# GNN and MoE layers on one core: the edge pass over three gathered rows of batches, its one-hots in two buffers

## What was changed

- A step's work now belongs to batches further apart: the sums are those of `b`, the lookup and the weights of `b+1`, the tops and the counts of `b+2`, the spreading of maxima and the building of one-hots of `b+3`.
- TensorE's step begins with `sum_up(b)` and `look_up(b+1)`, and ends with `place_sums(b)`. `bring` is done some steps of code earlier, and in the same step as the counts.
- `src_hot` and `cell_hot` get two buffers each, so that their builders wait for `built` a batch further back.
- `slot_tops` moves from PSUM bank 4 to bank 6, beside `total`, so that `spread_tops` waits for `placed`; `ex` moves within bank 4.
- GpSimd waits for `looked` in the place of `brought`, both for batch `g-3`.
- The masks are split into parts that are made at different times; `look_ready` is raised before `gap` is computed, and `fade` waits for `gap_ready`.
- The main loops do one turn of four batches fewer, and seven batches follow as unrolled code in the place of three. The work ahead of the loops is in another order; SyncE's transfers follow the new order.

```diff
 def each_batch(eng, q, step):
 
-    with eng.Fori(0, BODIES) as k:
+    with eng.Fori(0, BODIES - 1) as k:
         for u in range(BUF):
-            step(*[Batch(q, k, u + n) for n in range(4)])
-    for u in range(TAIL):
-        step(*[Batch(q, BODIES, u + n) if u + n < TAIL else None for n in range(4)])
+            step(*[Batch(q, k, u + n) for n in range(6)])
+    for u in range(BUF + TAIL):
+        step(*[Batch(q, BODIES - 1, u + n) if u + n < BUF + TAIL else None for n in range(6)])
...
-        src_hot, cell_hot, rows_to = sb("src_hot", [128, CB, 128], BF16), sb("cell_hot", [128, CB, CELLS], BF16), sb("rows_to", [128, CB // 2, 128], BF16)
+        src_hot, cell_hot, rows_to = two("src_hot", [128, CB, 128], BF16), two("cell_hot", [128, CB, CELLS], BF16), sb("rows_to", [128, CB // 2, 128], BF16)
...
         cells = [ps[0:TP, 2 + z, 0:CELLS] for z in range(2)]
         look = ps[:, 4, 0:2 * HEADS * CB].rearrange("p (j a h) -> p j a h", j=CB, a=2)
-        slot_tops = ps[:, 4, 256:256 + 2 * HEADS]
-        acc, total = ps[:, 5, 0:RW], ps[:, 6, 0:RW]
+        ex = ps[:, 4, 256:256 + CB * HEADS].rearrange("p (j h) -> p j h", h=HEADS)
+        acc, total, slot_tops = ps[:, 5, 0:RW], ps[:, 6, 0:RW], ps[:, 6, 384:384 + 2 * HEADS]
         numbers, cfirstw = ps[:, 7, 0:CELLS], ps[:, 7, CELLS:CELLS + NBT]
-        ex = ps[:, 4, 384:384 + CB * HEADS].rearrange("p (j h) -> p j h", h=HEADS)
...
@@ -540,7 +539,7 @@
                     before = b - BUF if b >= BUF else max(range(u, NBT, BUF)) - NBT
                     pool.wait_ge(summed, OPEN + q * NBT + before + 1)
                     if b >= 2:
-                        pool.wait_ge(brought, OPEN + q * NBT + max(b - BUF + 2, 1))
+                        pool.wait_ge(looked, OPEN + q * NBT + max(b - BUF + 2, 1))
...
-                def step(b, nxt, after, later):
-                    bring(b)
-                    if nxt:
-                        spread_chunks(nxt)
-                    look_up(b)
-                    if after:
-                        count(after, 0)
-                        count(after, 1)
-                    if nxt:
-                        fold_chunks(nxt)
-                    if after:
-                        count(after, 2)
-                        count(after, 3)
+                spread_chunks(b1)
+                count(b1, 0)
+                count(b1, 1)
+                fold_chunks(b1)
+                count(b1, 2)
+                count(b1, 3)
+                bring(b1)
+                spread_chunks(b2)
+
+                def step(b, one, two, three, four, five):
                     sum_up(b)
+                    if one:
+                        look_up(one)
+                    if two:
+                        fold_chunks(two)
+                        count(two, 0)
+                        count(two, 1)
+                        bring(two)
+                    if three:
+                        spread_chunks(three)
+                    if two:
+                        count(two, 2)
+                        count(two, 3)
                     place_sums(b)
...
-                def step(b, nxt, after, later):
-                    if after:
-                        last_hots(after)
-                        lay(after, 0)
-                        lay(after, 1)
-                    weigh(b)
-                    if later:
-                        bring_rows(later)
-                        row_hots(later, 0)
-                    if after:
-                        lay(after, 2)
-                        lay(after, 3)
-                    if nxt:
-                        fade(nxt)
+
+                def step(b, one, two, three, four, five):
                     keep_sums(b)
-                    if after:
-                        copy_left(after)
-                    if later:
-                        row_hots(later, 1)
+                    if one:
+                        weigh(one)
+                    if three:
+                        copy_left(three)
+                    if two:
+                        lay(two, 0)
+                        lay(two, 1)
+                    if one:
+                        fade(one)
+                    if three:
+                        bring_rows(three)
+                        row_hots(three, 0)
+                        row_hots(three, 1)
+                        last_hots(three)
+                    if two:
+                        lay(two, 2)
+                        lay(two, 3)
...
+            def mark_own(b):
                 dve.wait_ge(crow_in[b.side], b.by_side())
-                dve.wait_ge(fo_ready, b.count(1))
-                first = column(cfirstw, b).broadcast_to([128, 128])
-                nc.vector.tensor_tensor(hot_w[b.side][:], crow[b.side][:], first, ALU.is_equal)
-                nc.vector.tensor_tensor(nrow[b.side][:], crow[b.side][:], first, ALU.not_equal).then_inc(near_ready, 1)
+                nc.vector.tensor_tensor(hot_w[b.side][:], crow[b.side][:], column(cfirstw, b).broadcast_to([128, 128]), ALU.is_equal).then_inc(own_ready, 1)
+
+            def mark_others(b):
+                dve.wait_ge(crow_in[b.side], b.by_side())
+                nc.vector.tensor_tensor(nrow[b.side][:], crow[b.side][:], column(cfirstw, b).broadcast_to([128, 128]), ALU.not_equal).then_inc(near_ready, 1)
 
             def cell_hots(b, k):
-                dve.wait_ge(built, b.quarter(k - UNITS))
+                dve.wait_ge(built, b.quarter(k - 2 * UNITS))
                 at = b.i * CB + k * UC
                 now = s.hots[:, 0, at:at + UC] if isinstance(at, int) else s.hots[:, 0, bass.ds(at, UC)]
...
+            def mark_sums(b):
+                dve.wait_ge(summed, b.count(2))
+                nc.vector.tensor_tensor(blocks[b.side], bc(columns(drel, b), 2, W8), bc(numbers[:, 0:W8], 1, CB), ALU.is_equal)
...
             def spread_tops(b):
                 dve.wait_ge(brought, b.count())
+                dve.wait_ge(placed, b.count(2))
                 nc.vector.tensor_tensor(spots[b.side][:], bc(slot_tops, 1, CB), bc(of_chunk[:], 2, 2 * HEADS), ALU.mult).then_inc(spots_ready, 1)
 
...
-            def merge(b, nxt):
+            def merge(b):
                 dve.wait_ge(st_in, b.count() * 16 - 16 * OPEN)
-                dve.wait_ge(fo_ready, (nxt or b).count())
+                dve.wait_ge(fo_ready, b.count())
...
-                def step(b, nxt, after, later):
-                    if after:
-                        cell_hots(after, 0)
-                    spread_tops(b)
-                    if nxt:
-                        mask_batch(nxt)
-                    if after:
-                        cell_hots(after, 1)
-                    if nxt:
-                        chunk_tops(nxt)
-                    arguments(b)
-                    if after:
-                        cell_hots(after, 2)
-                    messages(b)
-                    if nxt:
-                        batch_tops(nxt)
-                    if after:
-                        mask_chunks(after)
-                    merge(b, nxt)
-
-                each_batch(dve, q, step)
+                mark_own(b2)
+                mark_others(b2)
+                mask_batch(b2)
+                for k in range(UNITS - 1):
+                    cell_hots(b2, k)
+                mark_others(b3)
+                batch_tops(b1)
+
+                def window(was, b, one, two, three, four):
+                    if one:
+                        spread_tops(one)
+                    if two:
+                        chunk_tops(two)
+                    if was:
+                        merge(was)
+                    if one:
+                        arguments(one)
+                    if two:
+                        batch_tops(two)
+                    if one:
+                        mark_places(one)
+                        messages(one)
+                    if three:
+                        mark_own(three)
+                        mask_batch(three)
+                        for k in range(UNITS - 1):
+                            cell_hots(three, k)
+                    if two:
+                        mark_sums(two)
+                    if four:
+                        mark_others(four)
+
+                window(None, b0, b1, b2, b3, b4)
+                each_batch(dve, q, window)
```

More of the change, by code:

```diff
@@ L460, in quarter @@
     def quarter(self, k):
-        return self.q * (4 * NBT) + self.i * 4 + k + OPEN + 1
+        return self.q * (4 * NBT) + self.i * 4 + k + 2 * UNITS + 1
     def landed(self):
@@ L519, in stage_flash @@
             "begun", "windows", "kept", "tops_kept", "near_ready", "masks_ready", "left_ready", "spread", "mx_ready", "folded", "top_ready", "look_ready")]
-        fo_ready, brought, spots_ready, looked, arg_ready, ex_ready, ex_kept, msg_ready, summed, part_ready, placed, merged = [sem(n) for n in (
-            "fo_ready", "brought", "spots_ready", "looked", "arg_ready", "ex_ready", "ex_kept", "msg_ready", "summed", "part_ready", "placed", "merged")]
```

(141 more changed lines are left out.)

20 lines of the change are left out of this document (6 added, 14 removed).

## The computation

```python
ft = (feat @ W).reshape(n, H, D)                      # n 3125, H 8, D 32
a1 = jnp.einsum('nhd,hd->nh', ft, attn_l)
a2 = jnp.einsum('nhd,hd->nh', ft, attn_r)
e = jax.nn.leaky_relu(a1[src] + a2[dst], negative_slope=0.2)
m = jax.ops.segment_max(e, dst, num_segments=n)
ex = jnp.exp(e - m[dst])
s = jax.ops.segment_sum(ex, dst, num_segments=n)
out = jax.ops.segment_sum(ft[src] * (ex / s[dst])[:, :, None], dst, num_segments=n)
return jax.nn.elu(out.reshape(n, H * D))
```

## The kernel as it stood

| | before |
|---|---|
| median of 3 runs | 2630.7 us (2629.93 to 2632.09) |
| profiled execution, its own time | 2634.82 us |
| its span | 2633.0 us |
| mean granted TensorE clock | 0.784 |
| busy: PE, DVE, ACT, POOL | 66%, 48%, 39%, 41% |
| edge pass at its steady rate | about 150 to 1500 us |

### Profiler output for the unedited kernel

The page is one execution under the profiler, slowest core; times in us unless marked ns, Lnnn a source line. Parts: engine busy times, 40 slices in busy tenths (PEclk is TensorE's granted clock), DMA queues, the critical chain, the costliest instruction groups (busy, mean ns, idle before and its releaser), DMA issues. The chain is left out here.

```text
span 2633.0 us, 37320 instructions
## 1 busy us (share of the span) xinstructions
PE 1731.1 (66%) x10023; PEld 1242.6 (47%) x10023; DVE 1251.0 (48%) x2638; ACT 1029.5 (39%) x2371; POOL 1068.1 (41%) x1178
## 2 busy tenths in 40 slices
PE   5355555565665566566556545599489996299986
PEld 4223332233333233233233324488379995288875
DVE  6655565566566566556556665211631025321114
ACT  3444454455455455455445423243320002032224
POOL 1655455455555545545545307233020103522221
PEclk9667677777677677777777755799699997599997
DMA  7344444444444444444445332576459972266744
GB/s 211 104 115 121 112 132 124 113 130 123 115 123 127 118 114 132 121 113 129 122 111 133 96 103 79 150 231 198 168 108 270 255 197 72 90 215 215 214 149 149
DMA packets 275021, 375.29 MB, mean 143 GB/s; under 512 B 64697, under 2 KB 213491, under 8 KB 274792
## 3 DMA queue, kind: packets, MB, share of 16 engines
q1 hardware_dynamic: 211648, 203.72, 28.3%
q0 software_dynamic: 50208, 141.48, 19.7%
q10 hardware_dynamic: 13078, 29.08, 3.3%
HBM read 247.01 MB, written 127.55 MB: 142 GB/s over the span
## 5 line engine op out<-in xcount | busy, mean ns | idle before, releaser
L546 POOL DMA_INDIRECT f_buf<-ftab,scol x806 | 766.8, 951 | 684.7 <-PE ps L671 417.0
L684 PE MATMUL ps<-f_buf,f_hot_e 128*32 128x272 f32 x1632 | 302.7, 551 | 411.5 <-issue 400.0
L684 PEld LDWEIGHTS ps<-f_buf,f_hot_e 128*32 128x32 f32 x1632 | 89.2, 134 | 598.4 <-issue 576.8
L773 ACT CAST f_stage<-ps 128x450 f16<-128x450 f32 x204 | 99.4, 538 | 584.2 <-remote 556.4
L877 DVE TENSOR_TENSOR f_cell_hot<-ps,hots 128x1800 bf16<-128x1800 f32 x155 | 313.8, 2027 | 3.5 <-issue 3.5
L657 PE MATMUL ps<-f_cell_hot,f_src_hot 128*128 128x450 bf16 x816 | 198.8, 379 | 141.9 <-issue 92.0
L894 DVE TENSOR_REDUCE f_bm<-ps 128x8 f32<-128x1024 f32 x51 | 62.4, 1224 | 452.4 <-remote 451.7
L763 ACT ACTIVATE f_rows_to<-iota,f_now_row 128x128 bf16<-128x128 f32 x816 | 249.6, 391 | 9.5 <-issue 9.3
L924 DVE TENSOR_TENSOR f_buf<-f_buf,ps 128x1024 f32<-128x1024 f32 x204 | 234.7, 1212 | 17.7 <-issue 17.0
L657 PEld LDWEIGHTS ps<-f_cell_hot,f_src_hot 128*128 128x128 bf16 x816 | 77.6, 104 | 238.7 <-issue 187.8
L1746 POOL DMA_INDIRECT ys<-y_y,y_to x68 | 66.5, 977 | 203.2 <-DVE y_y L1835 191.6
(11 more groups left out here) (432 smaller groups left out, 2913.4 us busy)
## 6 DMA issues: line engine op xcount, KB each, us to landing
y_wts<-in_L_ffn_w_dram SPq DMA_DIRECT2D x68, 512.0 KB, 4.1
xs<-zero_rows SPq DMA_DIRECT2D x33, 1032.0 KB, 22.3
counts<-f_stage SPq DMA_DIRECT2D x51, 450.0 KB
x_wts<-in_L_ffn_expert_w_dram SPq DMA_DIRECT2D x84, 256.0 KB
xs<-zero_rows SPq DMA_DIRECT2D x51, 403.1 KB
g_loaded<-counts ACTq DMA_DIRECT2D x10, 1350.0 KB, 15.4
f_buf<-ftab,scol POOLq DMA_INDIRECT x806
y_xr<-xs SPq DMA_DIRECT2D x34, 258.0 KB
```

Source lines behind the costliest of these rows:

```text
L546: nc.gpsimd.indirect_dma_start(out=buf[u][:, j, :], out_offset=None, in_=s.ftab, in_offset=bass.IndirectOffsetOnAxis(ap=s.scol[:, b * CB + ...
L684: last = nc.tensor.matmul(acc[quad * QUAD:(quad + 1) * QUAD, :], flat_e[b.side][:, at:at + QUAD], buf[b.slot][:, quad * QJ + r, :], start= ...
```

## On the chip

The edit saved 0.87% of the run time.

The changed kernel takes 2607.01 us (median of 10 runs, 2601.1 to 2613.37) beside 2630.34 us for the kernel before in the same rounds: a ratio of 0.9913, 95% interval 0.99 to 0.9926. It is faster, by 23 us, or 0.9%.

A forecast was written before the change was run, and what follows sets the result against it. The prediction took a loop between GpSimd's gathers and TensorE's sums, placing and bringing to set the batch, with no engine full. Sooner gathers (some 50 us) and less left behind the hold (30 us) made about 80 us: 2550 us, range 2370 to 2645.

The forecast's parts named there:

- tie the hold to gathers in flight: Steady edge pass: ScalarE and VectorE are held 11.2 and 9.6 us a batch, taken as tied to gathers in flight.
- The term that gave the gain: GpSimd's next gathers start after the sums and one lookup (0.70 us): about 1 us off each of 51 batches, some 50 us.
- The term that failed: TensorE's sums begin 10.5 us after the first gather, not 11.3, leaving less behind the hold: about 0.6 us a batch, 30 us.
- The way to slower that was named: Edge pass: sooner gathers lengthen the hold; longer unrolled end and fuller start add: about 2650 us; chance of slower 0.19.

## Review

### Why the prediction was right in its direction and wrong in its size

The prediction was that the time falls from 2630.7 to 2550 us, within 2370 to 2645. It fell by 23 us, to 2607.01: within the range, but under a third of the 80 us that were forecast.

**What set the time, before and after.** The main cause of the small gain is a hold that the reordering does not touch: in each batch of the edge pass SyncE and TensorE get their instructions handed out slowly, SyncE from some 6 us after the first of the 16 gathers and TensorE from 9 to 12 us, until 23 us after it, and TensorE's signals to the other engines come late. TensorE came back to full pace 23.2 us after the first gather before and 23.1 after. With rows of 64 bytes in the place of 1088 it came back at 23.0, and the kernel took 2604.61 us in one run: the hold does not come from their bytes. In every kernel that was run SyncE's last slow instruction lies 20.9 to 22.0 us after the first gather (medians), at whatever point of the work that was; and in the 6 of 32 batches of the changed kernel whose gathers ended 1.2 us late, full pace came 1.1 us late. So the prediction was right to tie the hold to gathers in flight. The last packet of the gathers ends 21.2 us after the first gather (median), nearly 2 us before full pace, so the landing itself is not the end of the hold.

**The term that gave the gain: right mechanism, two thirds of its size.** The next gathers were to start 1 us sooner after the sums, by a lookup in the place of copying, placing and bringing, which made 50 us. The way from the end of the sums to the next gather fell from 2.86 to 2.19 us in the mean, so by 0.67 us or 33 us in all. The 2.19 us are 0.35 until the lookup begins, 1.05 for the lookup and 0.79 from there to the gather. The prediction assumed a lookup of 0.70 us at once. The lookup is longer since it runs at the lower clock that is granted after TensorE's idle time in the hold: in one round it takes 1.22 us at a granted clock of 0.50, or 1.2 GHz. And it waits, because VectorE makes the spots for it behind a mask that waits for a row, and SyncE sends for that row only at the end of the hold. With that mask moved behind the spots the way was 1.93 us, and the kernel had 0.9836 of the time of the kernel before, where the change has 0.9913, some 20 us; part of these came from sums that ended earlier.

**The term that failed.** "Part of the 2.92 us that remain behind the hold goes, about 0.6 us a batch or 30 us": the sums were to begin earlier and so have less left. They did begin 2.3 us earlier (8.6 us after the first gather for 10.9), but 18.7 of 32 multiplications were left at the end of the hold for 15.9, and they ended at 25.8 us for 25.6. So in the place of a gain of 0.6 us a batch this term cost 0.2. The step that failed is that sums which begin sooner have less left: unsaid, it takes the hold to begin for TensorE at a fixed time. What is nearly fixed is a number of multiplications, 58.2 from the first gather until TensorE slows in the kernel before and 59.2 in the changed one, though that took 11.8 and 9.3 us. Of these 46 stood ahead of the sums before and 51 do now, because the placing, the bringing and the spreading come after the gathers have started and use the number up. With 12 of the 16 multiplications of the counts left out, 8.5 of the sums' were left, and the sums ended at 24.6 us. The two terms make 0.67 - 0.20 = 0.47 us a batch, or 23 us over 50 batches, which is the measured gain.

**The way to slower that was named** (gathers that start sooner lengthen the hold) did not come with this change, but its danger is real, in another form: the hold is not seen to be longer, but it strikes work that has to come first. The kernel before with GpSimd waiting for the sums alone took 2755.72 us (ratio 1.0501), and with only the bringing moved ahead of the placing its ratio was 1.0107. Each moved the next gathers towards the end of the sums, and the arguments or the messages of the batch fell into the hold; the sums began 25.6 and 19.5 us after the first gather for 10.9. In the changed kernel, with GpSimd waiting for the bringing as before, the ratio was 0.9944 (0.9918 to 0.9969), so the later wait for the lookup loses nothing.

**What stays open.** Why instructions and signals come slowly while gathers are under way is not shown, nor why TensorE gets some 58 multiplications out first. Spoken against are bytes, TensorE's clock (2.4 GHz was granted while it had already slowed) and the sums' own reads (the counts were struck too, when they stood there). Fewer gathers in a batch, or rows gathered in another way, were not tried, and all that is said of the hold comes from profiled executions; whether the profiler has a part in its length was not tried either; nor was it tried which of the other parts of the change (second buffers, the moved PSUM tile, the split masks) the order needs.

### What to carry to other kernels

When several engines all come back at the same moment, look for what ends there and measure from its start: moving work within the stretch then only changes which instruction stands still. Starting transfers sooner is not free if something is slow while they are under way; the work that the next round depends on has to be done before that begins. A wait whose giver the trace does not name can be for work that ended long ago: compare its end with the moment at which the semaphore counts. In a program-order engine, a wait for something late must not stand ahead of work that others wait for: one such mask, moved a step, was worth nearly as much as the whole reordering.

### What the runs showed of the hardware

- While GpSimd's indirect DMAs were under way, SyncE's register instructions took 0.7 us in the place of 0.04, and TensorE handed out a weight load or a multiplication every 0.7 to 2.1 us. TensorE felt it later than SyncE: in the changed kernel about 9 us after the first gather, SyncE at 6.4 us (mean of the first slow one). In six kernels TensorE started 57.5 to 60.0 multiplications from the first gather until it slowed.
- In the same stretch TensorE's semaphore counts came late: in the kernel before 14.9 us (median) after the folding that they tell of had ended by the trace.
- Sixteen gathers of 128 rows took GpSimd 19.9 us to issue with 1088 bytes a row and 19.9 us with 64 bytes.
